# Second attention of a two-layer block: readout added to the turned rows in PSUM, rows scaled by the softmax sum

## The chip, the cores and the metric

The kernel runs on all 8 cores of one Trainium2 chip. Each core computes one of the eight batch entries, 128 rows of 256 features, and no core talks to another. The time is that of the slowest core, in microseconds on the device (us), as the median of several runs.

## What is computed

The reference is a block of four steps on x, each of which adds something computed from the normalised rows. The change lies in the third step and its seam to the fourth:

```python
x = x + attention_0(layernorm(x), ctx)        # 16 heads
x = x + experts_0(layernorm(x))               # 16 routed experts, top 4, and a shared one
# third step: attention of the rows over the 128 context rows, one head, no projections
scores = where(mask, layernorm(x) @ mem.T / sqrt(256), -1e30)
attn = softmax(scores)
x = x + where(any(mask), attn @ mem, 0)
# fourth step
h = layernorm(x)
p = softmax(h @ gate_w.T); top 8 of 32 experts, normalised to a sum of 1
x = x + sum over experts of p * ((silu(h @ w_gate) * (h @ w_up)) @ w_down)
```

## The kernel before

Every engine has a program of its own, written out by hand in `program`; the engines meet only through semaphores (`wait_ge`, `then_inc`). Nothing reorders: what stands first in an engine's queue runs first. `link` on DVE makes the next DVE instruction wait for the one it wraps.

Both feed-forward layers are cut into groups of 512 hidden units, seven groups in the first layer and six in the second. For a group PE runs `front` (two blocks of matmuls, gate and up, six matmuls of 512 columns each: the rows and the weights are both split into a high and a low part, `hT_hi`, `hT_lo`, `w_hi`, `w_lo`), ACT takes silu of the gate, DVE multiplies by the up part and the expert's share (`gated`), PE turns the result (`turn_units`), ACT copies it to SBUF (`units_out`), and PE runs `down`, which adds into one PSUM bank. The weights come in by DMA, and ACT, DVE and POOL split them ahead of time.

Between the layers stands the second attention. PE turns the rows x (`turn(2, x)`) into `ps_turn`, DVE copies them to `hT`, PE computes the masked scores in `ps[4]`, DVE takes their maximum, ACT takes exp into `att` and the sum of each row into `rcol[:, 1:2]`. PE turns `att`, DVE copies it to `attT`, and PE multiplies it with `mem_c` (the context less the mean of each row) and with `mem`. DVE makes `h`, the rows less their mean plus the readout over the softmax sum; PE turns h (`turn(3, h)`); ACT (`features`, L429) copies the turned rows to `hT_hi`, DVE (`features`, L584) makes `hT_lo`, and the second layer's `experts` begin with `front`. The rows are not scaled by their deviation before the matmuls: `rstd[:, 3:4]`, made by `moments(3, ...)`, `root(3)` on ACT and `by_deviation(3)`, is put in later, in the router (L597, L616) and in silu (L444).

`stay_warm(n)` on PE runs n matmuls of zeros into `ps[7]`, which nobody reads; they fill PE's waits. `preload_act_table` on ACT loads the table of a function (Sqrt, Exp, Silu) ahead of its use; it stands in ACT's queue like any other instruction.

The lines of the seam: L476 exp, L478 the load of the Sqrt table, L662 to L674 DVE's part, L938 to L955 PE's part.

Of the kernel before, what the change touches and what calls it, by code (L numbers as in the profile page):

```python
# [13 lines left out]
ALU = mybir.AluOpType  # L14
ACT = mybir.ActivationFunctionType
# [7 lines left out]
P = 128  # L23
D = 256
KT = D // P
# [5 lines left out]
ROW_MASK, ROW_MAX, ROW_FAR = 24, 25, 26  # L31
NEG_Q, NEG_K, FAR = 2048.0, 2048.0, 2.0 ** 20
EPS = 1e-5
MASKED, LEAST, TINY = 1.6e31, -1e30, 1e-30

E0, K0, I0, SH = 16, 4, 176, 704
E1, K1, I1 = 32, 8, 96
# [13 lines left out]
WARM_NORM, WARM_SPLIT, WARM_COPY, WARM_EXP = (7, 2, 1), 2, 1, 2  # L51
# [79 lines left out]
def program(nc, a, out):  # L131
    with ExitStack() as ctx:
        def sb(name, shape, dt=F32):
            return ctx.enter_context(nc.sbuf_tensor(name, shape, dt))
# [9 lines left out]
        x = sb("x", [P, D])  # L144
        mem = sb("mem", [P, D])
        mem_c = sb("mem_c", [P, D])
        memT = sb("memT", [P, KT, P])
        h = sb("h", [P, D])
# [11 lines left out]
        valid = sb("valid", [P, 1])  # L160
# [20 lines left out]
        rstd = sb("rstd", [P, 4])  # L181
        hT = sb("hT", [P, KT, P])
        hT_hi = sb("hT_hi", [P, KT, P], F32R)
        hT_lo = sb("hT_lo", [P, KT, P], F32R)
        rout = sb("rout", [P, 6, E1 + 8])
        rcol = sb("rcol", [P, 8])
        top8 = sb("top8", [P, 8])
        by_scale = sb("by_scale", [P, 2])
        att = sb("att", [P, P])
        attT = sb("attT", [P, P])  # L190
# [3 lines left out]
        ident = late[:, AT_IDENT:AT_IDENT + P]  # L194
# [7 lines left out]
        ps = [ctx.enter_context(nc.psum_tensor(f"ps{i}", [P, UNITS], F32)) for i in range(8)]  # L202
# [4 lines left out]
        ps_turn, ps_logits = ps[2][:, 0:D], ps[2][:, D:D + E1]  # L207
# [10 lines left out]
        names = ("proj", "high", "low", "filled", "stacked", "v_done", "v_ready", "s1", "max", "q2_built", "q2_ready", "s2", "exp", "pv", "half_copied", "sums", "gathered", "by_sum", "spread")  # L218
        A = {n: sem("a_" + n) for n in names}
        names = ("stat", "root", "normed", "turned")  # L220
        N = [{n: sem(f"n{i}_{n}") for n in names} for i in range(4)]
        names = ("hT_hi", "hT_lo", "logits", "shift", "sg_in", "expd", "comb", "x_added")
        R = [{n: sem(f"r{i}_{n}") for n in names} for i in range(2)]
        names = ("mem_c", "mem_turned", "memT", "x_added", "hT", "scores", "top", "exp", "pT", "pT_copied", "read", "mask")
        B = {n: sem("b_" + n) for n in names}
        hi_done, lo_done = {w: sem("hi_" + w) for w in "AV"}, {w: sem("lo_" + w) for w in "VP"}
        names = ("g", "silu", "u", "gated", "turned", "copied", "down")
# [134 lines left out]
        def _(act):  # L362
# [48 lines left out]
            for i in range(HEADS + LAG):  # L411
                m = i - LAG
# [11 lines left out]
            copy_half(1)  # L424
            act.preload_act_table(ACT.Sqrt)

            def features(i, f):
                act.wait_ge(N[i]["turned"], 1)
                act.activation(hT_hi[:, :, :], ps_turn.rearrange("p (k n) -> p k n", k=KT), ACT.Copy).then_inc(f["hT_hi"], 1)  # L429

            def router(layer, f):
# [20 lines left out]
            def experts(first, last):  # L452
# [3 lines left out]
                for j in range(first, last + 1):  # L456
                    units_out(j)
                    if j + 2 <= last:
# [1 line left out]
                        silu(j + 2)  # L460
                        high.until(j + LEAD + 1)

            features(1, R[0])
            root(1)
            act.preload_act_table(ACT.Exp)
            high.until(AHEAD_HIGH)
# [8 lines left out]
            act.wait_ge(B["top"], 1)  # L475
            act.activation(att[:, :], ps[4][:, 0:P], ACT.Exp, bias=rcol[:, 0:1], scale=by_scale[:, 0:1],  # L476
                           accum_out=rcol[:, 1:2]).then_inc(B["exp"], 1)
            act.preload_act_table(ACT.Sqrt)  # L478
            features(3, R[1])
            root(3)  # L480
            act.preload_act_table(ACT.Exp)
            router(1, R[1])
# [4 lines left out]
        def _(dve):  # L487
# [3 lines left out]
            def moments(i, rows):  # L491
                link(dve.bn_stats(stats[:, :], rows[:, :]))
                dve.bn_aggr(mv[:, :], stats[:, :]).then_inc(N[i]["stat"], 1)

            def by_deviation(i):

                dve.wait_ge(N[i]["root"], 1)
                link(dve.reciprocal(rstd[:, i:i + 1], rstd[:, i:i + 1]))
# [83 lines left out]
            def features(i, f):  # L582
                dve.wait_ge(f["hT_hi"], 1)
                dve.tensor_tensor(hT_lo[:, :, :], ps_turn.rearrange("p (k n) -> p k n", k=KT), hT_hi[:, :, :].bitcast(F32),  # L584
                                  ALU.subtract).then_inc(f["hT_lo"], 1)

            def router(layer, f):

                r = rstd[:, 2 * layer + 1:2 * layer + 2]
                e, top = (E0, E1)[layer], (K0, K1)[layer]  # L590
                pad = 8 - top
                sh, ex, pr, left, cu, cb = (rout[:, j, 0:e + pad] for j in range(6))
                if pad:
                    link.aside(dve.memset(pr[:, e:e + pad], -1.0))
                dve.wait_ge(f["logits"], 1)
                link(dve.tensor_reduce(rcol[:, 0:1], ps_logits[:, 0:e], AX, ALU.max, negate=True))
                dve.tensor_scalar(sh[:, 0:e], ps_logits[:, 0:e], rcol[:, 0:1], r, ALU.add, ALU.mult).then_inc(f["shift"], 1)  # L597
                if layer == 0:
                    dve.tensor_scalar(rcol[:, 3:4], ps_logits[:, E0:E0 + 1], r, None, ALU.mult).then_inc(f["sg_in"], 1)
                dve.wait_ge(f["expd"], 1)  # L600
                link(dve.reciprocal(rcol[:, 1:2], rcol[:, 1:2]))
                link(dve.tensor_scalar(pr[:, 0:e], ex[:, 0:e], rcol[:, 1:2], None, ALU.mult))
                link(dve.max(top8[:, :], pr[:, 0:e]))
                if pad:
                    link(dve.memset(top8[:, top:8], -1.0))
                link(dve.match_replace(left, top8[:, :], pr, 0.0))
                link(dve.scalar_tensor_tensor(cu[:, 0:e], pr[:, 0:e], 1.0, left[:, 0:e], ALU.mult, ALU.subtract,
                                              accum_out=rcol[:, 2:3]))
                link(dve.tensor_scalar(rcol[:, 2:3], rcol[:, 2:3], 1e-9, None, ALU.max))
                link(dve.reciprocal(rcol[:, 2:3], rcol[:, 2:3]))  # L610
                if layer == 0:
                    dve.wait_ge(f["expd"], 2)
                    link(dve.tensor_scalar(rcol[:, 4:5], rcol[:, 4:5], 1.0, None, ALU.add))
                    link(dve.reciprocal(rcol[:, 4:5], rcol[:, 4:5]))
                    link.aside(dve.tensor_scalar(comb[:, E0:E0 + 1], rcol[:, 4:5], r, None, ALU.mult))
                link(dve.tensor_scalar(cb[:, 0:e], cu[:, 0:e], rcol[:, 2:3], r, ALU.mult, ALU.mult))  # L616
# [43 lines left out]
            link(dve.tensor_reduce(rcol[:, 2:3], ps[4][:, 0:P], AX, ALU.max))  # L660

            dve.scalar_tensor_tensor(rcol[:, 0:1], rcol[:, 2:3], LEAST, by_scale[:, 1:2], ALU.max, ALU.mult).then_inc(B["top"], 1)  # L662
            dve.wait_ge(B["pT"], 1)
            dve.tensor_copy(attT[:, :], ps[5][:, 0:P]).then_inc(B["pT_copied"], 1)
            link(dve.tensor_scalar(rcol[:, 1:2], rcol[:, 1:2], TINY, None, ALU.max))
            link(dve.reciprocal(rcol[:, 3:4], rcol[:, 1:2]))
            link(dve.tensor_tensor(rcol[:, 3:4], rcol[:, 3:4], valid[:, :], ALU.mult))

            dve.wait_ge(B["read"], 1)
            dve.scalar_tensor_tensor(h[:, :], ps[4][:, 0:D], rcol[:, 3:4], h[:, :], ALU.mult, ALU.add).then_inc(N[3]["normed"], 1)  # L670
            dve.wait_ge(N[3]["normed"], 1)
            moments(3, h)
            dve.wait_ge(B["read"], 2)
            link(dve.scalar_tensor_tensor(x[:, :], ps[5][:, D:2 * D], rcol[:, 3:4], x[:, :], ALU.mult, ALU.add))  # L674
            features(3, R[1])
            by_deviation(3)
            router(1, R[1])
            experts(G0, GROUPS - 1, 1).then_inc(R[1]["x_added"], 1)

        @block.tensor  # L680
        def _(pe):
            def stay_warm(n, bank=7):

                for _ in range(n):
                    pe.matmul(ps[bank][:, :], zeros[:, 0:P], zeros[:, :], start=True, stop=True)  # L685
# [163 lines left out]
            def turn(i, rows):  # L849

                for k in range(KT):
                    m = pe.transpose(ps_turn[:, k * P:(k + 1) * P], rows[:, k * P:(k + 1) * P], ident)  # L852
                m.then_inc(N[i]["turned"], 1)
# [81 lines left out]
            stay_warm(WARM_COPY)  # L935
            pe.wait_ge(B["memT"], 1)
            pe.wait_ge(B["mask"], 1)
            pe.wait_ge(B["hT"], 1)  # L938
            o = ps[4][:, 0:P]
            pe.matmul(o, ones_row[:, :], mask1[:, :], start=True, stop=False)  # L940
            for k in range(KT):
                m = pe.matmul(o, hT[:, k, :], memT[:, k, :], start=False, stop=(k == KT - 1))
            m.then_inc(B["scores"], 1)
# [1 line left out]
            pe.wait_ge(B["exp"], 1)  # L945
            pe.transpose(ps[5][:, 0:P], att[:, :], ident).then_inc(B["pT"], 1)
            stay_warm(WARM_COPY)
            pe.wait_ge(B["pT_copied"], 1)
            pe.matmul(ps[4][:, 0:D], attT[:, :], mem_c[:, :], start=True, stop=True).then_inc(B["read"], 1)
            pe.matmul(ps[5][:, D:2 * D], attT[:, :], mem[:, :], start=True, stop=True).then_inc(B["read"], 1)  # L950

            stay_warm(WARM_NORM[2])
            pe.wait_ge(N[3]["normed"], 1)
            turn(3, h)
            stay_warm(WARM_SPLIT)  # L955
            experts(G0, GROUPS - 1, 1)


# [91 lines left out]
```

## Time and profile before

| what | us |
|---|---|
| median of 3 runs | 121.13 (120.97 to 121.28) |
| the profiled execution | 120.99 |
| span of its slowest core (core 4) | 119.2 (all cores 118.7 to 119.2) |
| TensorE busy | 112.4, 94% of the span |
| VectorE busy | 75.4, 63% |
| ScalarE busy | 70.4, 59% |
| GpSimd busy | 33.4, 28% |

A busy share is a mean over the whole program; the rows further down are those of single stretches. The page's view of the chain follows the work that ended last from its end back to what released it. Times in a timeline are counted from the span's start. PE stands for the matmuls and PEld for the loads of their weights, which run beside them. An fp32 matmul that is no turn shows as two passes, each with its own weight load, so two such matmuls have four rows.

### The profile page before, as it was taken

Reading aid. Unit: us, or ns where it says so; the run is one execution under the profiler, and the core shown is the slowest. Engines: PE = TensorE matmul, PEld = TensorE weight load, DVE = VectorE, ACT = ScalarE, POOL = GpSimd, SP = SyncE. Lnnn points to the kernel's source line nnn. Section 1 sums busy time; section 2 is a strip of 40 time slices with the busy share of each in tenths; the row PEclk is TensorE's granted clock in tenths of the full one; section 3 lists DMA queues with packets and bytes.
Section 4 is the critical chain, followed back from the end, with each engine's and each line's share of the span. In section 5 each row is a group of like instructions: output and inputs, shape, how many; then the busy total and the mean of one; then the engine's idle time right before and its main releaser. Section 6 shows DMA issues by size and latency. Waiting matters only on the chain.

```text
span 119.2 us, 1876 instructions; the slowest of 8 cores (118.7 to 119.2 us)
## 1 busy us (share of the span) xinstructions
PE 112.4 (94%) x612; PEld 78.9 (66%) x612; DVE 75.4 (63%) x197; ACT 70.4 (59%) x127; POOL 33.4 (28%) x41
## 2 busy tenths in 40 slices
PE   6999999999999889999999999996999999999990
PEld 2535466536355548888888899842588888888880
DVE  0564477545799474899986596574828997540401
ACT  4059518183766539949959567678549899132210
POOL 8510920344444000043224042140000499300000
PEclk9999999999999999999999999999999999999999
DMA  3899967999994002810999999999980000000001
GB/s 103 164 302 312 308 160 216 344 366 349 335 352 164 0 3 78 231 43 0 287 231 296 257 316 309 307 333 334 337 334 16 0 0 3 0 5 0 0 0 44
DMA packets 6785, 21.57 MB, mean 181 GB/s; under 512 B 884, under 2 KB 1784, under 8 KB 6776
## 3 DMA queue, kind: packets, MB, share of 16 engines
q1 hardware_dynamic: 6632, 21.32, 57.1%
q10 hardware_dynamic: 144, 0.13, 0.4%
q8 instruction: 5, 0.08, 0.3%
q14 instruction: 4, 0.03, 0.1%
HBM read 21.32 MB, written 0.13 MB: 180 GB/s over the span
## 4 chain that ended last, share of the span: by engine, by line
PE 90%; DVE 5%; issue 1%; ACT 0%; DVEq 0%
PE ps L885 30%; PE ps L906 19%; PE ps L685 13%; PE ps L731 7%; PE ps L895 5%; PE ps L763 4%; PE ps L746 2%; PE ps L699 2%; DVE neg_max L521 1%; PE ps L776 1%; PE ps L852 1%; PE ps L789 1%; PE ps L791 1%; DVE x L638 1%; PE ps L845 1%
## 5 line engine op out<-in xcount | busy, mean ns | idle before, releaser
L289 POOL TENSOR_TENSOR w_lo<-raw,w_hi 128x512 fp32r<-128x512 f32 x19 | 29.0, 1535 | 66.9 <-ACT w_hi L363 65.4
L363 ACT ACTIVATE w_hi<-raw 128x512 fp32r<-128x512 f32 x48 | 27.6, 623 | 0.0
L289 DVE TENSOR_TENSOR w_lo<-raw,w_hi 128x512 fp32r<-128x512 f32 x33 | 25.4, 813 | 3.0 <-ACT w_hi L363 2.8
L906 PE MATMUL ps<-w_down,unitT 128*128 128x256 f32 (+1 forms) x104 | 24.5, 380 | 0.0
L685 PE MATMUL ps<-zeros 128*128 128x512 bf16 x71 | 22.3, 414 | 1.3 <-DVE zeros L535 1.2
L625 DVE SCALAR_TENSOR_TENSOR arena<-arena,rout,ps 128x96 f32<-128x96 f32 (+12 forms) x59 | 15.2, 325 | 11.0 <-ACT arena L444 10.2
L906 PEld LDWEIGHTS ps<-w_down,unitT 128*128 128x128 f32 (+1 forms) x104 | 18.8, 190 | 2.4 <-issue 0.3
L885 PE MATMUL ps<-w_hi,hT_hi 128*128 128x512 f32 (+1 forms) x52 | 17.9, 426 | 0.1
L521 DVE TENSOR_REDUCE neg_max<-ps 128x2 f32<-128x512 f32 x16 | 11.1, 693 | 9.4 <-PE ps L731 9.4
L885 PE MATMUL ps<-w_lo,hT_hi 128*128 128x512 f32 (+1 forms) x52 | 16.1, 391 | 0.0
L885 PE MATMUL ps<-w_hi,hT_lo 128*128 128x512 f32 (+1 forms) x52 | 16.0, 389 | 0.0
L444 ACT ACTIVATE arena<-ps,rstd 128x512 f32<-128x512 f32 (+1 forms) x13 | 8.7, 683 | 9.7 <-PE ps L885 9.6
L395 ACT ACTIVATE arena<-ps 128x512 f32<-128x512 f32 x16 | 8.9, 596 | 6.5 <-PE ps L731 6.5
L450 ACT ACTIVATE unitT<-ps 128x512 f32<-128x512 f32 x13 | 7.8, 597 | 7.6 <-PE ps L895 7.3
L685 PEld LDWEIGHTS ps<-zeros 128*128 128x128 bf16 x71 | 5.6, 104 | 8.8 <-issue 4.7
L885 PEld LDWEIGHTS ps<-w_hi,hT_lo 128*128 128x128 f32 x52 | 9.8, 188 | 2.1
L885 PEld LDWEIGHTS ps<-w_lo,hT_hi 128*128 128x128 f32 x52 | 9.8, 188 | 2.1
L885 PEld LDWEIGHTS ps<-w_hi,hT_hi 128*128 128x128 f32 x52 | 9.3, 189 | 2.4 <-ACT hT_hi L429 1.1
L731 PE MATMUL ps<-k_st,q_st 32*128 32x256 f32 x32 | 7.9, 326 | 0.5 <-DVE neg_max L521 0.5
L731 PEld LDWEIGHTS ps<-k_st,q_st 32*128 32x128 f32 x32 | 4.7, 182 | 5.2 <-issue 3.5
L895 PE MATMUL ps<-late,arena 128*128 128x128 f32 (+1 forms) x52 | 7.8, 272 | 0.0
L895 PEld LDWEIGHTS ps<-late,arena 128*128 128x128 f32 (+1 forms) x52 | 6.4, 140 | 1.6
(149 smaller groups left out, 108.2 us busy)
## 6 DMA issues: line engine op xcount, KB each, us to landing
raw<-in_weights SPq DMA_DIRECT2D x26, 512.0 KB, 8.2
w_down<-in_weights SPq DMA_DIRECT2D x13, 512.0 KB, 9.8
late<-in_late SPq DMA_DIRECT2D x1, 242.0 KB, 3.5
gather<-in_gather SPq DMA_DIRECT2D x1, 144.0 KB, 10.7
proj<-in_proj ACTq DMA_DIRECT2D x1, 131.0 KB, 2.8
x<-in_x SPq DMA_DIRECT2D x1, 128.0 KB, 2.6
mem<-in_mem SPq DMA_DIRECT2D x1, 128.0 KB, 2.6
out_x<-x SPq DMA_DIRECT2D x1, 128.0 KB, 1.9
```

The lines of the kernel that those rows point to most:

```text
L289: eng.tensor_tensor(piece("lo", j, p), piece("raw", j, p), piece("hi", j, p).bitcast(F32), ALU.subtract).then_inc(lo_done[who], 1)
L363: high = Splitter(act, "A", lambda o, i: act.activation(o, i, ACT.Copy))
L395: act.activation(prob[:, i % PROBS, :], ps_exp(i)[:, :], ACT.Exp, scale=float(HD) ** -0.5).then_inc(A["exp"], 1)
L444: act.activation(gate[:, j % 2, 0:n], ps[j % 2][:, 0:n], ACT.Silu, scale=rstd[:, layer:layer + 1]).then_inc(F["silu"], 1)
L450: act.activation(unitT[:, j % 2, :], ps[6 + j % 2][:, :], ACT.Copy).then_inc(F["copied"], 1)
L521: dve.tensor_reduce(neg_max[:, c % 2, :, g * SLOT + ROW_MAX], ps[4 + i % 2][:, :].rearrange("p (t s) -> p t s", t=KT), AX, ALU.max, negate ...
L625: ins = dve.scalar_tensor_tensor(unit[:, j % 2, at:end], gate[:, j % 2, at:end], comb[:, e:e + 1], ps[4 + j % 2][:, at:end], ALU.mult, ALU ...
L685: pe.matmul(ps[bank][:, :], zeros[:, 0:P], zeros[:, :], start=True, stop=True)
L731: m = pe.matmul(o, lhs, rhs, start=True, stop=True)
L885: m = pe.matmul(o, rows_part[:, k, :], weights_part[:, slot, b, k * UNITS:k * UNITS + n], start=(i == 0), stop=(i == len(steps) - 1))
L895: m = pe.transpose(ps[6 + j % 2][0:n, c * P:(c + 1) * P], unit[:, j % 2, c * P:c * P + n], ident)
L906: m = pe.matmul(ps_acc, unitT[0:n, j % 2, u], w_down[0:n, j % DOWN_RING, w], start=(j == first and c == 0), stop=(j == last and c == chunk ...
```

## The change

PE no longer turns the finished rows h. DVE scales h (still without the readout) by the row's softmax sum, at least 0.5 (`weight`); PE turns the scaled rows by a matmul against the identity into `ps_turn`, and adds the readout, not divided by the sum, onto them in the same place: `mem_c` against `attT`, half by half. What lies in `ps_turn` is then the turned h times the softmax sum, and the division goes into `rstd[:, 3:4]`, which is multiplied by `weight[:, 1:2]`, the sum's reciprocal. `valid` (0 where a batch entry has no valid context row) is put in while `attT` is copied; this copy is ACT's now, ahead of the load of the Sqrt table. The readout that goes into x is computed behind the turned rows, in `ps[7]`. DVE updates x behind `hT_lo`, and the moments are taken of x instead of h. Three fillers of zeros go. The wait for `hT` on PE now stands behind the mask row's matmul.

```diff
-MASKED, LEAST, TINY = 1.6e31, -1e30, 1e-30
+MASKED, LEAST, LEAST_WEIGHT = 1.6e31, -1e30, 0.5
...
+        weight = sb("weight", [P, 2])
...
-        names = ("mem_c", "mem_turned", "memT", "x_added", "hT", "scores", "top", "exp", "pT", "pT_copied", "read", "mask")
+        names = ("mem_c", "mem_turned", "memT", "x_added", "hT", "scores", "top", "exp", "pT", "pT_copied", "scaled", "read", "hT_built", "mask")
...
-            def features(i, f):
-                act.wait_ge(N[i]["turned"], 1)
+            def features(turned, f):
+                act.wait_ge(turned, 1)
...
-            features(1, R[0])
+            features(N[1]["turned"], R[0])
...
+            act.wait_ge(B["pT"], 1)
+            act.activation(attT[:, :], ps[5][:, 0:P], ACT.Copy, scale=valid[:, 0:1]).then_inc(B["pT_copied"], 1)
-            features(3, R[1])
+            features(B["hT_built"], R[1])
...
             link(dve.tensor_reduce(rcol[:, 2:3], ps[4][:, 0:P], AX, ALU.max))
 
             dve.scalar_tensor_tensor(rcol[:, 0:1], rcol[:, 2:3], LEAST, by_scale[:, 1:2], ALU.max, ALU.mult).then_inc(B["top"], 1)
-            dve.wait_ge(B["pT"], 1)
-            dve.tensor_copy(attT[:, :], ps[5][:, 0:P]).then_inc(B["pT_copied"], 1)
-            link(dve.tensor_scalar(rcol[:, 1:2], rcol[:, 1:2], TINY, None, ALU.max))
-            link(dve.reciprocal(rcol[:, 3:4], rcol[:, 1:2]))
-            link(dve.tensor_tensor(rcol[:, 3:4], rcol[:, 3:4], valid[:, :], ALU.mult))
-
+            dve.wait_ge(B["exp"], 1)
+            link(dve.tensor_scalar(weight[:, 0:1], rcol[:, 1:2], LEAST_WEIGHT, None, ALU.max))
+            dve.tensor_scalar(h[:, :], h[:, :], weight[:, 0:1], None, ALU.mult).then_inc(B["scaled"], 1)
+            link(dve.reciprocal(weight[:, 1:2], weight[:, 0:1]))
+
+            dve.wait_ge(B["hT_built"], 1)
+            features(3, R[1])
             dve.wait_ge(B["read"], 1)
-            dve.scalar_tensor_tensor(h[:, :], ps[4][:, 0:D], rcol[:, 3:4], h[:, :], ALU.mult, ALU.add).then_inc(N[3]["normed"], 1)
-            dve.wait_ge(N[3]["normed"], 1)
-            moments(3, h)
-            dve.wait_ge(B["read"], 2)
-            link(dve.scalar_tensor_tensor(x[:, :], ps[5][:, D:2 * D], rcol[:, 3:4], x[:, :], ALU.mult, ALU.add))
-            features(3, R[1])
+            link(dve.scalar_tensor_tensor(x[:, :], ps[7][:, 0:D], weight[:, 1:2], x[:, :], ALU.mult, ALU.add))
+            moments(3, x)
             by_deviation(3)
+            link(dve.tensor_scalar(rstd[:, 3:4], rstd[:, 3:4], weight[:, 1:2], None, ALU.mult))
             router(1, R[1])
             experts(G0, GROUPS - 1, 1).then_inc(R[1]["x_added"], 1)
 
...
             stay_warm(WARM_COPY)
             pe.wait_ge(B["memT"], 1)
             pe.wait_ge(B["mask"], 1)
-            pe.wait_ge(B["hT"], 1)
             o = ps[4][:, 0:P]
             pe.matmul(o, ones_row[:, :], mask1[:, :], start=True, stop=False)
+            pe.wait_ge(B["hT"], 1)
             for k in range(KT):
                 m = pe.matmul(o, hT[:, k, :], memT[:, k, :], start=False, stop=(k == KT - 1))
             m.then_inc(B["scores"], 1)
...
             pe.wait_ge(B["exp"], 1)
             pe.transpose(ps[5][:, 0:P], att[:, :], ident).then_inc(B["pT"], 1)
             stay_warm(WARM_COPY)
+            pe.wait_ge(B["scaled"], 1)
+            for k in range(KT):
+                pe.matmul(ps_turn[:, k * P:(k + 1) * P], h[:, k * P:(k + 1) * P], ident, start=(k == 0), stop=False,
+                          skip_group_check=True)
             pe.wait_ge(B["pT_copied"], 1)
-            pe.matmul(ps[4][:, 0:D], attT[:, :], mem_c[:, :], start=True, stop=True).then_inc(B["read"], 1)
-            pe.matmul(ps[5][:, D:2 * D], attT[:, :], mem[:, :], start=True, stop=True).then_inc(B["read"], 1)
-
-            stay_warm(WARM_NORM[2])
-            pe.wait_ge(N[3]["normed"], 1)
-            turn(3, h)
-            stay_warm(WARM_SPLIT)
+            for k in range(KT):
+                m = pe.matmul(ps_turn[:, k * P:(k + 1) * P], mem_c[:, k * P:(k + 1) * P], attT[:, :], start=False, stop=(k == KT - 1),
+                              skip_group_check=True)
+            m.then_inc(B["hT_built"], 1)
+            pe.matmul(ps[7][:, 0:D], attT[:, :], mem[:, :], start=True, stop=True).then_inc(B["read"], 1)
             experts(G0, GROUPS - 1, 1)
 
 
```

In the lists of the queues below, a row is one instruction or several of one kind: line, operation, output<-inputs, shape, and the semaphores that it waits for. The first is ACT's queue from the first expert layer's last weight pieces (L363) to the second layer's router exp (L434), before:

```order
L363 ACTIVATE w_hi<-raw 128x512 [waits ld_w3_1] x2
L472 ACT_TABLE_LOAD
L368 ACTIVATE rstd<-mv 128x1 [waits n2_stat]
L474 ACT_TABLE_LOAD
L476 ACTIVATE att,rcol<-ps,rcol,by_scale 128x128 [waits b_top]
L478 ACT_TABLE_LOAD
L429 ACTIVATE hT_hi<-ps 128x256 [waits n3_turned]
L368 ACTIVATE rstd<-mv 128x1 [waits n3_stat]
L481 ACT_TABLE_LOAD
L434 ACTIVATE rout,rcol<-rout 128x32 [waits r1_shift]
```

The same queue in the changed kernel, whose line numbers are a few higher:

```order
L364 ACTIVATE w_hi<-raw 128x512 [waits ld_w3_1] x2
L473 ACT_TABLE_LOAD
L369 ACTIVATE rstd<-mv 128x1 [waits n2_stat]
L475 ACT_TABLE_LOAD
L477 ACTIVATE att,rcol<-ps,rcol,by_scale 128x128 [waits b_top]
L480 ACTIVATE attT<-ps,valid 128x128 [waits b_pT]
L481 ACT_TABLE_LOAD
L430 ACTIVATE hT_hi<-ps 128x256 [waits b_hT_built]
L369 ACTIVATE rstd<-mv 128x1 [waits n3_stat]
L484 ACT_TABLE_LOAD
L435 ACTIVATE rout,rcol<-rout 128x32 [waits r1_shift]
```

The copy of attT, which waits for the turned att, has come in between exp and the load of the Sqrt table.

PE's queue from the score matmuls to the first expert matmul, before (a row of `ps<-zeros` is a filler):

```order
L940 MATMUL ps<-mask,ones_row 128x128 [waits b_hT,b_mask,b_memT]
L942 MATMUL ps<-memT,hT 128x128 x2
L685 MATMUL ps<-zeros 128x512 x2
L946 MATMUL ps<-late,att 128x128 [waits b_exp]
L685 MATMUL ps<-zeros 128x512
L949 MATMUL ps<-mem_c,attT 128x256 [waits b_pT_copied]
L950 MATMUL ps<-mem,attT 128x256
L685 MATMUL ps<-zeros 128x512
L852 MATMUL ps<-late,h 128x128 [waits n3_normed]
L852 MATMUL ps<-late,h 128x128
L685 MATMUL ps<-zeros 128x512 x2
L885 MATMUL ps<-w_hi,hT_hi 128x512 [waits lo_V,lo_P,hi_V,f_silu,hi_A,r1_hT_hi]
```

And in the changed kernel:

```order
L940 MATMUL ps<-mask,ones_row 128x128 [waits b_mask,b_memT]
L943 MATMUL ps<-memT,hT 128x128 [waits b_hT]
L943 MATMUL ps<-memT,hT 128x128
L686 MATMUL ps<-zeros 128x512 x2
L947 MATMUL ps<-late,att 128x128 [waits b_exp]
L686 MATMUL ps<-zeros 128x512
L951 MATMUL ps<-late,h 128x128 [waits b_scaled]
L951 MATMUL ps<-late,h 128x128
L955 MATMUL ps<-attT,mem_c 128x128 [waits b_pT_copied]
L955 MATMUL ps<-attT,mem_c 128x128
L958 MATMUL ps<-mem,attT 128x256
L886 MATMUL ps<-w_hi,hT_hi 128x512 [waits lo_V,lo_P,hi_V,f_silu,hi_A,r1_hT_hi]
```

The turn of h now comes before the readout and waits for the scaled rows alone; the readout for x is the last work ahead of the experts, and no filler stands behind the one that follows the turn of att.

DVE's queue from the row maximum to the router's first operation, before:

```order
L662 SCALAR_TENSOR_TENSOR rcol<-rcol,by_scale 128x1 [waits dve_chain]
L664 COPY attT<-ps 128x128 [waits b_pT]
L665 TENSOR_SCALAR rcol<-rcol 128x1
L666 RECIPROCAL rcol<-rcol 128x1 [waits dve_chain]
L667 TENSOR_TENSOR rcol<-rcol,valid 128x1 [waits dve_chain]
L670 SCALAR_TENSOR_TENSOR h<-ps,rcol,h 128x256 [waits b_read,dve_chain]
L492 BN_STATS stats<-h 128x6 [waits n3_normed]
L493 BN_AGGR mv<-stats 128x2 [waits dve_chain]
L674 SCALAR_TENSOR_TENSOR x<-ps,rcol,x 128x256 [waits b_read]
L584 TENSOR_TENSOR hT_lo<-ps,hT_hi 128x256 [waits r1_hT_hi,dve_chain]
L498 RECIPROCAL rstd<-rstd 128x1 [waits n3_root]
L596 TENSOR_REDUCE rcol<-ps 128x1 [waits r1_logits,dve_chain]
```

And in the changed kernel:

```order
L665 SCALAR_TENSOR_TENSOR rcol<-rcol,by_scale 128x1 [waits dve_chain]
L667 TENSOR_SCALAR weight<-rcol 128x1 [waits b_exp]
L668 TENSOR_SCALAR h<-h,weight 128x256 [waits dve_chain]
L669 RECIPROCAL weight<-weight 128x1
L587 TENSOR_TENSOR hT_lo<-ps,hT_hi 128x256 [waits r1_hT_hi,b_hT_built,dve_chain]
L674 SCALAR_TENSOR_TENSOR x<-ps,weight,x 128x256 [waits b_read]
L495 BN_STATS stats<-x 128x6 [waits dve_chain]
L496 BN_AGGR mv<-stats 128x2 [waits dve_chain]
L501 RECIPROCAL rstd<-rstd 128x1 [waits n3_root]
L677 TENSOR_SCALAR rstd<-rstd,weight 128x1 [waits dve_chain]
L599 TENSOR_REDUCE rcol<-ps 128x1 [waits r1_logits,dve_chain]
```

The update of x and the moments have moved from ahead of hT_lo to behind it.

## Rows read from the trace of the kernel before

**Rows 1.** The profile's page: shares of the chain; granted TensorE clock in 40 slices.

```profile
PEclk9999999999999999999999999999999999999999
...
PE 90%; DVE 5%; issue 1%; ACT 0%; DVEq 0%
```

**Rows 2.** Busy us of the engines over six stretches from 86.0 to 116.4.

```profile
sum 30.40, PE 30.40 PEld 25.47 DVE 16.47 ACT 16.48 POOL 8.40; mean PE 5.07 PEld 4.25 DVE 2.75 ACT 2.75 POOL 1.40
```

**Rows 3.** Timeline around the scores: start us, us, engine, line, operation, [idle before <-releaser].

```profile
80.31 0.39 DVE L654 COPY hT<-ps 128x256 f32<-128x256 f32 x1
...
80.64 1.28 ACT L474 ACT_TABLE_LOAD   x1
...
80.81 0.09 PEld L940 LDWEIGHTS ps<-mask,ones_row 1*128 1x128 bf16 x1 [0.78 <-issue]
...
80.98 0.71 PE L942 MATMUL ps<-memT,hT 128*128 128x128 f32 x4
80.98 0.34 DVE L502 TENSOR_SCALAR h<-x,mv 128x256 f32<-128x256 f32 x1
```

**Rows 4.** Timeline from exp to the first expert matmul.

```profile
82.33 0.46 ACT L476 ACTIVATE att<-ps,rcol,by_scale 128x128 f32<-128x128 f32 x1 [0.40 <-DVE rcol L662]
...
82.89 1.28 ACT L478 ACT_TABLE_LOAD   x1
...
82.93 0.33 PE L946 MATMUL ps<-late,att 128*128 128x128 f32 x1 [0.81 <-ACT att L476]
...
83.30 0.29 DVE L664 COPY attT<-ps 128x128 f32<-128x128 f32 x1 [1.00 <-PE ps L946]
...
84.45 0.48 DVE L670 SCALAR_TENSOR_TENSOR h<-ps,rcol,h 128x256 f32<-128x256 f32 x1 [0.41 <-PE ps L949]
...
84.99 0.44 PE L852 MATMUL ps<-late,h 128*128 128x128 f32 x2
...
85.46 0.38 ACT L429 ACTIVATE hT_hi<-ps 128x256 fp32r<-128x256 f32 x1 [1.29 <-PE ps L852]
...
85.90 0.30 PEld L885 LDWEIGHTS ps<-w_hi,hT_hi 128*128 128x128 f32 x2 [0.54 <-ACT hT_hi L429]
```

**Rows 5.** Durations on ACT by line: ns min/median/max, first and last start.

```profile
L379 ACT ACTIVATE k_st<-ps,proj x2: 460/466/473, 8.1 to 11.6; 128x256 fp32r<-128x256 f32 x2
...
L450 ACT ACTIVATE unitT<-ps x13: 593/597/600, 52.3 to 113.0; 128x512 f32<-128x512 f32 x13
```

**Rows 6.** Passes of the two matmuls against the identity in the first attention, likewise.

```profile
L845 PE MATMUL ps<-late,by_sum_rows x4: 275/275/377, 40.6 to 41.0; 128*128 128x128 f32 x4
```

**Rows 7.** Timeline of what runs beside and behind hT_hi, up to the first turned units.

```profile
84.97 0.43 DVE L492 BATCH_NORM_STATS2 stats<-h 128x6 f32<-128x256 f32 x1
...
85.53 0.45 DVE L674 SCALAR_TENSOR_TENSOR x<-ps,rcol,x 128x256 f32<-128x256 f32 x1
85.74 0.19 ACT L368 ACTIVATE rstd<-mv 128x1 f32<-128x1 f32 x1
...
86.02 0.42 DVE L584 TENSOR_TENSOR hT_lo<-ps,hT_hi 128x256 fp32r<-128x256 f32 x1
...
86.36 0.15 DVE L498 RECIPROCAL rstd<-rstd 128x1 f32<-128x1 f32 x1
...
88.25 0.19 DVE L596 TENSOR_REDUCE rcol<-ps 128x1 f32<-128x32 f32 x1 [1.74 <-PE ps L868]
...
88.82 0.23 ACT L434 ACTIVATE rout<-rout 128x32 f32<-128x32 f32 x1 [1.58 <-DVE rout L597]
...
89.16 1.28 ACT L483 ACT_TABLE_LOAD   x1
...
90.46 1.29 ACT L444 ACTIVATE arena<-ps,rstd 128x512 f32<-128x512 f32 x2
...
91.24 2.66 DVE L625 SCALAR_TENSOR_TENSOR arena<-arena,rout,ps 128x96 f32<-128x96 f32 x12
...
93.36 0.59 PEld L895 LDWEIGHTS ps<-late,arena 128*128 128x128 f32 x4
```

## Prediction

> **What bounds the kernel now.** I read the chain by engine first, then the stretches, then the instructions around the second attention in order of time. The chain lies on PE for 90% of the span [rows 1]. From 86.0 us to 116.4 us, the expert groups of the second feed-forward layer, PE has work in 30.40 of 30.40 us [rows 2], so nothing fed to PE there comes late and the end moves one for one with the moment at which that stretch begins. It begins at 85.90, when ACT has written hT_hi, and PE waited 0.54 us for it [rows 4]. Ahead of it stands the second attention, where each engine waits for the one before: hT copied at 80.70, the score matmuls, the row maximum on DVE, exp on ACT, the turn of att on PE, the copy of attT on DVE, the readout matmul, h on DVE, the turn of h, hT_hi on ACT [rows 3, 4]. The fillers of zeros on PE lie in the waits. The change is about this chain alone, so I price it from hT (80.70) to the first expert matmul (85.90).
>
> **Scores.** L940 (mask row) used to wait for hT although it doesn't read it; now it runs ahead of that wait. Its weight load began at 80.81 and the two score matmuls at 80.98 [rows 3]. Without it they can begin at 80.81 at the latest and 80.75 at best (0.05 us after hT, as L946 stands behind exp in rows 4): a gain of 0.17 to 0.23 us, and I take 0.20 (bounds 0.10 and 0.25). ACT covers it: the Exp table is there at 80.64 + 1.28 = 81.92, and exp, which began at 82.33, now begins at 82.13. ACT's exp with its accumulator read ended at 82.88, where the next load starts at 82.89 [rows 4]; now 82.69.
>
> **From exp to hT_hi.** Removed from the chain: the copy of attT by DVE (0.29), the readout's 256 columns into another bank, the scaling and adding of h (0.48) and the turn of h (0.44) [rows 4]. In their place there are two routes, and the later one counts.
>
> *ACT's route.* The copy of attT is now ACT's, and stands in ACT's queue ahead of the load of the Sqrt table. That load used to start at once behind exp, at 82.89, and had ended at 84.17, long before hT_hi was asked for at 85.46 [rows 4]: it was hidden under the turn, the copy, the readout and h. Now it starts only when the copy is done. Turn of att 82.73 to 83.06 (0.33). Copy from 83.09: 128 columns from PSUM with a scale per row. Copies without one take 0.597 for 512 columns [rows 5] and 0.383 for 256 (hT_hi, 0.38 in rows 4), so 0.28 for 128. An operand per row adds 0.466 - 0.383 = 0.08 [rows 5]: 0.36. The bounds are 0.28 (it costs nothing) and 0.46 (exp on 128 columns, which has two). I take 0.36: the copy ends at 83.45. Load 83.47 to 84.75. hT_hi 84.77 to 85.15, PE's first expert matmul at 85.21 (0.06 behind, as 85.84 to 85.90 in rows 4).
>
> *PE's route.* DVE takes the softmax sum at 82.72, its floor 0.15 (the small operation L498 in rows 7), 0.04 for the link, the scaling of h 0.34 (like L502 in rows 3; 0.48 like L670 at most): rows ready at 83.25. The filler behind the turn of att is over by then. PE then runs two matmuls of h against the identity and two of mem_c on attT. Each such matmul is two passes; four passes in a row took 0.71 us in L942 [rows 3], and L845, a matmul against the same identity, has passes of 0.275 that begin some 0.13 apart [rows 6]. Eight passes from 83.30 are 7 x 0.13 + 0.28 = 1.2 us and end near 84.5; attT is there from 83.5, when the first four are not through yet. So hT could be read at about 84.5, 0.25 us before the table is there. The table load is the late one, and PE's route has 0.25 us of cover; without that cover each late us costs one.
>
> The readout for x (one more matmul on PE behind) and the waits of DVE for hT_built hold nothing: DVE's queue has only work of this kind behind that wait.
>
> So the start of the experts moves from 85.90 to 85.21: a gain of 0.69 us, of which 0.20 are the scores' and 0.49 the rest. With the bounds 0.28 and 0.46 of the copy and those of the scores it is 0.49 to 0.82.
>
> **What is moved behind hT_hi.** DVE now updates x (0.45), takes the moments and, after root on ACT, the reciprocal and one more multiply, all behind hT_lo. In rows 7 the moments begin at 84.97 and root ends at 85.93: 0.96 us. Counted from hT_hi's end 85.15: hT_lo to 85.61 (0.42), x to 86.10, moments and root to 87.07, reciprocal and multiply to 87.43. The logits are asked for at 88.25 before [rows 7], now 87.56: the scale is ready in time. ACT's load of the Exp table follows root: 87.08 to 88.36. The router's exp began at 88.82, which is 88.13 after the shift; it now waits for the table until 88.38, so 0.25 us of the gain is lost on this side branch. Behind it the Silu table, silu (90.46 before) and gated (91.24 before; six of its twelve pieces, 1.33 us, belong to the first group, so 92.57) all move by 0.44 only. PE turns the first units at 93.36 [rows 7] and now asks at 92.67; the units are there at 92.13. Cover before: 0.79 us; after: 0.54 us. So this costs nothing on the path, and would cost only beyond 0.54 us.
>
> **The sum.** The profiled execution took 120.99 us, of which the slowest core's span is 119.2 and 1.8 lie around it. 120.99 - 0.69 = 120.30. The median is 121.13, 0.14 above, and I give the time against it: 121.13 - 0.69 = 120.44 us, 0.57% less. What can be told from no change is about 0.3%, or 0.36 us.
>
> **Rivals.**
>
> *The table gets in the way doubly (slower).* Only the mechanism in rows: should ACT stand still behind the late load for as long again (1.28 us), hT_hi would begin at 86.05 and PE at 86.49, 0.59 later than before: 121.72. It decides from 0.69 us of such standing. Against it: the Silu load runs from 89.16 to 90.44 and silu begins at 90.46 [rows 7], 0.02 behind. The Trainium skill, "ScalarE: Activation LUTs", section "What ACT_TABLE_LOAD costs", has just this rule: about 1.38 us of drain come on top of the load's 1.28 at each switch of sets. The trace shows the load's 1.283 and no drain behind it; by the page the sum would be an estimate of 121.8. Chance 0.04.
>
> *PE's passes end last.* If the eight passes that add up in one bank go one behind the other, 0.275 us each [rows 6], they end at 83.30 + 2.20 = 85.50 and PE starts its experts at about 86.0: 121.2. If they go at 0.18 (0.71 for four) and the scaling of h takes 0.48, they end at 84.9 and the time is 120.6. For it: no row shows eight such passes in a row. Against it: L942 adds into one place and is no slower than L845. Middle 120.9, chance 0.12.
>
> *The table is not in the way.* If the load runs beside the copy or the wait, PE's route counts: hT_hi at 84.52, PE at 84.96, a gain of 0.94: 120.2. Against it: every load here begins when the instruction before it has ended. Chance 0.06.
>
> *PE's clock falls (slower).* Three fillers of zeros go (one ahead of the turn of h, two behind), and PE will wait some 0.4 us for hT_hi with nothing to do. At the lower of the two levels, 1.2 GHz, work takes twice its time: 1.05 us of expert work at that level eat the gain and 0.36 more, which is where slower begins; the first front and router alone, 85.90 to about 88.0, would make 121.13 + 2.1 - 0.69 = 122.5. Against it: the clock's row shows 9 in all slices, also where PE was busy six tenths [rows 1], and the gaps of 0.5 to 0.8 us in this chain didn't lower it. The Trainium skill, "TensorE: Matmul & The Clock Gate", section "What's actually happening", has the slow level as the default that activity releases; nothing here was slow. Chance 0.05.
>
> *The gain is given back later.* If router and gated come 0.54 + 0.69 us later than I think, or another feeder of PE has less cover than I see, the start of the experts is early and the end is not: 121.1. PE's full stretch speaks against it. Chance 0.03.
>
> **How the numbers follow.** Forecast 0.70, with a range of its own of 120.2 to 120.8 (the bounds above and 0.1 of scatter). Over all cases 120.0 to 120.9 holds the forecast, the table out of the way and half of the late passes: 0.82. Faster: 0.69 of the forecast, 0.06 of the free table and 0.05 of the late passes, 0.80. Within 0.3%: 0.07 of the late passes, 0.03 given back and 0.01 of the forecast, 0.11. Slower: 0.09, the clock and the standing table.
>
> **What would show it.** In the profile after: score matmuls 0.2 us nearer to hT; ACT's Sqrt load directly behind the copy of attT and hT_hi directly behind that load, with PE idle ahead of it though its passes are over; first expert matmul 2.5 us behind the end of exp instead of 3.0; router's exp waiting for its table; PE full from there to the end. I am wrong if hT_hi waits for PE rather than for the table, if PE gets gaps at the first turn of units, or if the clock's row falls.

## The result and the profile after

The changed kernel takes 120.28 us (median of 4, 120.16 to 120.40), the kernel before 121.08 beside it: a ratio of 0.9932 with a 95% interval of 0.9915 to 0.9949, 0.8 us less. The forecast was 120.44. Counts of executions further down leave out the few in a slower state, in which a core had a mean clock under 0.98. The profiled execution took 120.40 with a span of 118.5 on its slowest core, against 120.99 and 119.2.

The view of the chain in order of time shows the whole of it on the slowest core (start us, us, what):

```profile
80.48 0.32 DVE hT L657
80.80 0.04 issue
80.84 0.73 PE ps L943 x4
...
82.19 0.56 ACT att L477 x2
82.75 0.04 issue
82.79 0.34 PE ps L947
83.13 0.02 issue
83.16 0.37 ACT attT L480
83.53 0.02 issue
83.54 1.28 ACT L481
84.83 0.01 issue
84.84 0.39 ACT hT_hi L430
85.23 0.04 issue
85.27 1.65 PE ps L886 x6
```

Three pieces are to be seen. The score matmuls now follow hT by 0.04 us; before, the mask row stood between them and the first pass came 0.28 us after hT [rows 3]. Behind exp the chain no longer goes through PE's readout and DVE's h, but stays on ACT: copy of attT, table load, hT_hi. And the longest piece of it ahead of the experts is the load, L481, 1.28 us; PE's eight passes, which hT_hi needs too, run beside it and are over sooner, as the next rows show. Cores reach this stage at slightly different times, so I count from the sum x at the end of the first layer (DVE's add: 79.29 before on core 4, 79.38 here on core 0): 85.90 - 79.29 = 6.61 us to the first expert matmul before, 85.27 - 79.38 = 5.89 now. That is 0.72 us less, and every core of each profile gives the same two numbers to 0.02.

What PE and DVE did meanwhile, in the timeline of the same core, answers to [rows 4, 7] (start us, us, engine, line, operation, and the idle time before it):

```profile
82.96 0.35 DVE L668 TENSOR_SCALAR h<-h,weight 128x256 f32<-128x256 f32 x1
...
83.37 0.71 PE L951 MATMUL ps<-late,h 128*128 128x128 f32 x4
...
83.92 0.61 PE L955 MATMUL ps<-attT,mem_c 128*128 128x128 f32 x4
...
85.35 0.42 DVE L587 TENSOR_TENSOR hT_lo<-ps,hT_hi 128x256 fp32r<-128x256 f32 x1 [1.97 <-ACT hT_hi L430]
...
86.89 0.20 ACT L369 ACTIVATE rstd<-mv 128x1 f32<-128x1 f32 x1 [1.67 <-DVE mv L496]
...
87.11 1.28 ACT L484 ACT_TABLE_LOAD   x1
...
88.40 0.23 ACT L435 ACTIVATE rout<-rout 128x32 f32<-128x32 f32 x1
...
90.04 1.27 ACT L445 ACTIVATE arena<-ps,rstd 128x512 f32<-128x512 f32 x2
...
90.81 2.66 DVE L628 SCALAR_TENSOR_TENSOR arena<-arena,rout,ps 128x96 f32<-128x96 f32 x12
...
92.68 0.59 PEld L896 LDWEIGHTS ps<-late,arena 128*128 128x128 f32 x4
```

The eight passes end at 83.92 + 0.61 = 84.53, 0.31 us before hT_hi begins: they are not what it waits for. The router's exp begins at 88.40, straight behind its table; the branch behind x is later against the experts than before (silu 4.77 us behind the first expert matmul, 4.56 before), and still PE doesn't wait for it. From the first expert matmul to the last add it takes 115.74 - 85.27 = 30.47 us (116.44 - 85.90 = 30.54 before), so the whole of the 0.7 us arrives at the end.

### The profile page after: what moved, and what is told of

The parts are those of the page before. It is cut to its first block, busy times and chain, and to the rows that moved or that the text cites. A ratio compares the mean times of both kernels' runs of the same rounds, so it can differ in the third digit from the quotient of the medians.

```text
span 118.5 us, 1877 instructions; the slowest of 8 cores (117.6 to 118.5 us)
## 1 busy us (share of the span) xinstructions
PE 111.9 (94%) x613; PEld 78.9 (67%) x613; DVE 75.4 (64%) x196; ACT 70.9 (60%) x128; POOL 33.6 (28%) x41
## 4 chain that ended last, share of the span: by engine, by line
PE 89%; DVE 5%; ACT 2%; issue 1%; DVEq 0%
PE ps L886 31%; PE ps L907 19%; PE ps L686 13%; PE ps L732 7%; PE ps L896 5%; PE ps L764 4%; PE ps L747 2%; PE ps L700 2%; DVE neg_max L524 1%; ACT L481 1%; PE ps L777 1%; PE ps L792 1%; PE ps L790 1%; DVE x L641 1%; PE ps L943 1%
## 5 line engine op out<-in xcount | busy, mean ns | idle before, releaser
L686 PE MATMUL ps<-zeros 128*128 128x512 bf16 x68 | 21.4, 416 | 1.3 <-DVE zeros L538 1.2
```

## The experiments

The theory: 0.2 us of the gain are the moved wait, 0.5 the shorter way behind exp, and the table load limits the second; the branch of x lies beside the experts. The rivals are that PE's passes are the late ones, that the branch is on the path, and that the clock hangs on the fillers. Times are medians, with the kernel before on the same chip beside them.

**The moved wait alone, and everything but the moved wait.** First the edit to the kernel before, whose opposite was made to the changed one:

```diff
-            pe.wait_ge(B["hT"], 1)
             o = ps[4][:, 0:P]
             pe.matmul(o, ones_row[:, :], mask1[:, :], start=True, stop=False)
+            pe.wait_ge(B["hT"], 1)
```

> The kernel before with the wait for hT put behind the mask row's matmul and nothing else. Theory: the score matmuls follow hT 0.2 us earlier and all behind them moves along: 121.08 - 0.2 = 120.9 us. Rival (the mask row's matmul lay beside the wait for hT): no change, 121.1.

> The changed kernel with the wait for hT ahead of the mask row's matmul again. Theory: 0.2 us of the gain go, 120.28 + 0.2 = 120.5 us; 0.5 to 0.6 stay, which are the chain's behind exp. Rival (the mask row's matmul is hidden): 120.3.

Measured: 120.74 us for the wait alone, 120.62 for the change without it. In the traces the way from the add to the first expert matmul is 6.38 us with the wait alone (6.61 before: 0.23 less) and 6.12 without it (5.89: 0.23 more), on the cores at the full clock. So the split is 0.23 and 0.49, and the rival that the mask row was hidden is out. But the times don't add up to the traces: beside the 121.30 of the kernel before in those runs, the wait alone brought 0.5 us (ratio 0.9956, 0.9940 to 0.9972). Where the other 0.3 us come from is shown further down.

**The copy of attT on DVE, the load straight behind exp.**

```diff
-            act.wait_ge(B["pT"], 1)
-            act.activation(attT[:, :], ps[5][:, 0:P], ACT.Copy, scale=valid[:, 0:1]).then_inc(B["pT_copied"], 1)
...
             dve.tensor_scalar(h[:, :], h[:, :], weight[:, 0:1], None, ALU.mult).then_inc(B["scaled"], 1)
+            dve.wait_ge(B["pT"], 1)
+            dve.tensor_scalar(attT[:, :], ps[5][:, 0:P], valid[:, 0:1], None, ALU.mult).then_inc(B["pT_copied"], 1)
```

> The changed kernel with the copy of attT on DVE, behind the scaling of h; on ACT the Sqrt load follows exp at once. Theory (the load is what hT_hi waits for): the load ends some 0.8 us before it is asked for, hT_hi follows PE's eight passes, 0.25 to 0.3 us earlier than now: 120.0 us. Rival (PE's passes end last anyway): 120.3. Rival (the copy, now behind h on DVE, comes too late for the passes of mem_c): above 120.3.

Measured: 120.01 us, ratio to the kernel before 0.9892 (0.9875 to 0.9909). Its timeline:

```profile
82.73 1.28 ACT L479 ACT_TABLE_LOAD   x1
...
83.20 0.34 DVE L668 TENSOR_SCALAR attT<-ps,valid 128x128 f32<-128x128 f32 x1
...
83.89 0.61 PE L955 MATMUL ps<-attT,mem_c 128*128 128x128 f32 x4
...
84.53 0.38 ACT L430 ACTIVATE hT_hi<-ps 128x256 fp32r<-128x256 f32 x1 [0.53 <-PE ps L955]
```

The load is over at 84.01 and ACT waits 0.53 us for PE. Counted from the add, hT_hi begins 0.28 us earlier than in the changed kernel, and the experts after 5.62 us, 0.27 earlier. The load was the late one, PE's route was next, at the distance that the prediction had given it.

**Two loads in place of one, in either kernel.**

```diff
+            act.preload_act_table(ACT.Silu)
             act.preload_act_table(ACT.Sqrt)
```

> The changed kernel with a second table load (Silu) ahead of the Sqrt load behind the copy of attT. Theory (the load is on the path in full): + 1.28 us, 121.56. Rival (PE's passes are last, with the load just ahead of them): + 1.0, 121.3. Rival (a load costs ACT more than its 1.28): + 2.6, 122.9.

> The kernel before with a second table load (Silu) ahead of the Sqrt load behind exp. Theory: there the load had 1.29 us of idle time behind it, so a second one of 1.28 us just fits: + 0.0 to 0.05, 121.1 us. Rival (a load on ACT costs its 1.28 us wherever it stands): 122.4.

Measured: 121.55 us in the changed kernel, 1.27 more than its 120.28; from the add to the first expert matmul it is 7.18 us in the trace (5.89). In the kernel before no change: ratio 0.9994, 0.9979 to 1.0008. ACT's queue in the timeline, the changed kernel's first, then the one before:

```profile
83.47 1.28 ACT L481 ACT_TABLE_LOAD   x1
84.76 1.28 ACT L482 ACT_TABLE_LOAD   x1
86.05 0.38 ACT L430 ACTIVATE hT_hi<-ps 128x256 fp32r<-128x256 f32 x1
```

```profile
82.87 1.28 ACT L478 ACT_TABLE_LOAD   x1
84.16 1.28 ACT L479 ACT_TABLE_LOAD   x1
85.45 0.38 ACT L429 ACTIVATE hT_hi<-ps 128x256 fp32r<-128x256 f32 x1
```

The same instruction costs nothing in one kernel and its full 1.28 us in the other: the change moved it from under a wait onto the path. hT_hi begins 0.01 behind the second load. The Trainium skill ("ScalarE: Activation LUTs", section "What ACT_TABLE_LOAD costs") adds some 1.38 us of drain to each switch; the load's 1.28 agrees, and a drain doesn't show in these rows.

**The branch of x.** One run puts the update of x ahead of hT_lo, one puts three more bn_stats, results unused, ahead of the moments.

```diff
             dve.wait_ge(B["hT_built"], 1)
-            features(3, R[1])
             dve.wait_ge(B["read"], 1)
             link(dve.scalar_tensor_tensor(x[:, :], ps[7][:, 0:D], weight[:, 1:2], x[:, :], ALU.mult, ALU.add))
+            features(3, R[1])
```

> The changed kernel with DVE's update of x ahead of hT_lo instead of behind it. Theory: DVE is idle there until hT_hi is done, the update fits in that wait, hT_lo is still in time for PE's fifth matmul, and the moments, root and router come 0.3 to 0.45 us earlier on a branch that has 0.54 us of cover anyway: no change, 120.3 us. Rival (the moved branch already holds the experts up): 119.9 to 120.0.

> The changed kernel with three more bn_stats of x ahead of the moments (1.4 us on DVE behind hT_lo, results thrown away). Theory: 0.54 us of it are covered, PE waits at the first turn of units for the rest: + 0.8 to 0.9 us, 121.1 to 121.2. Rival (the branch is on the path already): + 1.4, 121.7. Rival (it has far more cover): 120.3.

Measured: 120.24 us, no change, with x first, though silu then begins at 89.79 instead of 90.04. With 1.38 us more on the branch: 121.27, 0.99 more, so some 0.4 us of it were covered. PE now waits at three places, in the timeline of the slowest core:

```profile
91.39 1.27 ACT L445 ACTIVATE arena<-ps,rstd 128x512 f32<-128x512 f32 x2
...
92.22 0.70 PE L889 MATMUL ps<-w_hi,hT_hi 128*128 128x512 f32 x2 [0.55 <-ACT arena L445]
...
93.59 0.45 PEld L899 LDWEIGHTS ps<-late,arena 128*128 128x128 f32 x4 [0.18 <-DVE arena L628]
...
99.21 0.30 PEld L889 LDWEIGHTS ps<-w_hi,hT_hi 128*128 128x128 f32 x2 [0.42 <-ACT w_hi L364]
```

The first is for the first silu, with which the third group's matmuls can take over its bank. The second is for the first units to turn, the place that the prediction named. The third is for weights that ACT, whose queue the lengthened branch has made late, has still to split. Counted from the first expert matmul, and against the same instructions of the changed kernel, PE's matmuls behind these waits begin 0.70, 0.80 and 0.98 us later, the same on every core to 0.03. Of the 1.38 us each place thus covers what is left: 0.68 at the silu, 0.58 at the turn (0.54 forecast), and only 0.40 at the weights, for which the prediction had no term.

**No fillers.** The four that the changed kernel still has between the turn of x and the readout are taken out.

> The changed kernel without the four fillers of zeros that it still has between the turn of x and the readout (one behind the turn of x, two behind the scores, one behind the turn of att). Theory: they lie in PE's waits, no change, 120.3 us. Rival (the clock hangs on them): granted clock under 1 in the experts that follow and 0.4 us or more on top, 120.7 and above.

Measured: 120.95 us as the median of all twelve, from 120.25 up. The execution at 120.25 had every core at the full clock; of 80 cores 40 had a mean granted clock of 0.986. Core 0 of the profiled execution is one of them, here by stretches (length of the stretch, busy us of PE, PEld, DVE, ACT and POOL with their instructions, granted clock, DMA's share and GB/s):

```profile
80.00:81.00 1.00, 0.71 (x4) 0.52 (x4) 0.72 (x6) 0.99 (x1) 0.00 (x0) 1.00 0.97 340
81.00:82.00 1.00, 0.00 (x0) 0.00 (x0) 0.39 (x2) 0.83 (x3) 0.00 (x0) 1.00 1.09 328
82.00:83.00 1.00, 0.69 (x4) 0.50 (x5) 0.58 (x3) 0.56 (x3) 0.00 (x0) 1.00 0.93 320
83.00:84.00 1.00, 1.00 (x8) 1.00 (x7) 0.00 (x0) 1.00 (x1) 0.00 (x0) 0.50 1.04 344
84.00:85.00 1.00, 1.00 (x5) 0.66 (x4) 0.04 (x1) 0.48 (x2) 0.00 (x0) 0.50 0.96 340
85.00:86.00 1.00, 1.00 (x4) 0.81 (x4) 0.97 (x3) 0.00 (x0) 0.00 (x0) 0.50 1.09 320
86.00:87.00 1.00, 1.00 (x5) 0.81 (x4) 0.66 (x4) 0.49 (x2) 0.00 (x0) 0.80 0.94 340
```

After a stretch with little on PE the clock is at the lower level, 1.2 GHz, in the slices from 83 to 86 and in part of the next: the turn of h, the readout and the first experts. My theory said that the fillers only lie in waits; the rival was right here.

**One filler more in the kernel before.** That leaves the 0.3 us that the moved wait brought beyond its trace. The runs list the mean clock of every core, and the kernel before has cores at 0.986 too. The clock of each core, in these executions:

| kernel | cores at 0.986 | median us |
|---|---|---|
| before | 81 of 528 | 121.0 without such a core, 121.3 with one or more |
| before, wait moved | 0 of 40 | 120.74 |
| before, two loads | 14 of 96 | 120.95 without, 121.43 with |
| changed | 0 of 32 | 120.28 |
| changed, wait put back | 8 of 96 | 120.57 without, 120.74 with |
| changed, x first | 0 of 48 | 120.24 |
| changed, long branch | 0 of 96 | 121.27 |
| changed, copy on DVE | 0 of 32 | 120.01 |
| changed, two loads | 0 of 88 | 121.55 |
| changed, no fillers | 40 of 80 | 120.25 without, 120.94 with |

To tell the moved work from the moved wait, this run leaves the wait and adds a filler in the same gap:

```diff
             turn(2, x)
-            stay_warm(WARM_COPY)
+            stay_warm(WARM_COPY + 1)
```

> The kernel before with one more filler of zeros behind the turn of x, where PE waits 0.42 us for hT. In the runs so far the kernel before had cores at a mean granted clock of 0.986 in most executions, 121.3 us then and 121.0 without; with the mask row's matmul moved into this wait there was none. Theory (the clock falls to 1.2 GHz because PE is idle too much between the turn of x and exp, and any work there holds it): no core at 0.986 or hardly one, 121.0 us in all executions. Rival (the clock hangs on something else, or on chance): cores at 0.986 as often as before, 121.3.

Measured: no core of 80 at 0.986 (15 of 120 in the kernel before beside it), 120.94 us, all executions between 120.81 and 121.12; ratio 0.9973, 0.9959 to 0.9986. So one matmul of zeros more in the wait for hT was enough to hold the clock, and the mask row's matmul, moved into that wait, does the same in the changed kernel as long as the other fillers stay.

**A version beyond both.** With the copy on DVE, PE's passes and hT_hi are the chain. Here the second half of the turned rows has a bank of its own, and ACT copies the first half while PE works on the second (further lines do the same for hT_lo, and PE's first expert matmul waits for the first half alone):

```diff
-            features(B["hT_built"], R[1])
+            for k in range(KT):
+                act.wait_ge(B["hT_built"], k + 1)
+                act.activation(hT_hi[:, k, :], part_at(k), ACT.Copy).then_inc(R[1]["hT_hi"], 1)
```

> The kernel with the copy of attT on DVE, and hT_hi in two halves: the second half of the turned rows in a bank of its own, ACT copies the first half while PE still adds to the second, the expert matmuls begin when the first half is there. Theory (PE's passes and the copy to hT_hi are now the chain): the first half is built 0.25 us earlier and its copy takes 0.28 in place of 0.38: 0.3 us less than with the copy on DVE alone, 119.7. Rival (the second half is what PE waits for, one matmul later): 119.9 to 120.0.

Measured: 119.62 us, ratio 0.9866 (0.9848 to 0.9885) to the kernel before.

```profile
83.83 0.61 PE L964 MATMUL ps<-attT,mem_c 128*128 128x128 f32 x4
...
84.26 0.50 ACT L485 ACTIVATE hT_hi<-ps 128x128 fp32r<-128x128 f32 x2 [0.30 <-PE ps L964]
...
84.59 0.75 PE L895 MATMUL ps<-w_hi,hT_hi 128*128 128x512 f32 x2
```

hT_hi begins while PE's last passes run, and the first expert matmul comes 5.29 us after the add (84.59 - 79.30), 0.33 less than with the copy on DVE alone.

## Where the prediction held and where it didn't

- *Scores, 0.20 us.* The traces show 0.23, the upper end of the two values worked out.
- *From exp to the experts, 0.49 us.* 0.72 - 0.23 = 0.49. The copy on ACT took 0.37 (0.36 forecast), the load began 0.01 behind it, hT_hi 0.02 behind the load.
- *The load is the late one, PE's route has 0.25 us of cover.* Shown by the run with the copy on DVE: 0.27 came back. The eight passes took 1.16 us from 83.37 (1.2 forecast).
- *The branch of x costs nothing on the path, cover 0.54 us at the first turn of units.* The router's exp came at 88.40 (88.38 forecast), the first units were there at 90.81 + 1.33 = 92.14 and asked for at 92.68, 0.54 us later, and no wait arose. But that place was not the one that decides: with the branch lengthened, PE met it first at the silu that the third group waits for, and lost most at the weights that ACT splits later, where 0.40 us are covered. I had looked at one consumer of the branch, and not at those ahead of it and behind it in PE's queue.
- *The clock.* This is the step that failed. The text says that the gaps of 0.5 to 0.8 us in this chain didn't lower the clock; that was one execution. In the later runs 50 of 66 executions of the kernel before had at least one core at 0.986. The sign was wrong too: the rival asked whether the three fillers taken out would let the clock fall, and without them none of 32 cores fell, while the moved mask row fills a gap and keeps it from falling. That this hardly touched the forecast time is luck: the four executions of the kernel before beside the result (120.97 to 121.28) have a median of 121.08, near the 121.0 of executions without a core at 0.986, which were only 16 of the 66. 121.0 - 120.3 = 0.7 is the chain, as summed. From a usual 121.3 the same sum would have given 120.6, 0.3 above the result; against such an execution the change brings 1.0.

## What to carry to other kernels

A table load, or any fixed piece that was hidden under a wait, has to be priced again as soon as something is put ahead of it in its queue: here shortening the chain made the load its longest link, and the engine that takes over the copy should have been the one without a load behind it. An instruction that doesn't need the awaited data belongs ahead of the wait, and on PE such work in a gap also held the clock here. One profiled execution at the full clock doesn't show that a gap is harmless; the clocks of all cores in many executions do. Where a branch is said to have cover, follow it to each of its consumers in the queue, not to the most obvious one alone.

## What the runs showed of the hardware

The clock of single cores falls in a gap that others pass unharmed, in the same program and the same execution. In the run of the kernel before with two loads, core 5 was one of two at 0.986, and core 4 beside it at 0.998 had the full clock through this stage. PE on core 5 in the timeline:

```profile
80.88 0.59 PE L686 MATMUL ps<-zeros 128*128 128x512 bf16 x2
82.28 0.33 PE L947 MATMUL ps<-late,att 128*128 128x128 f32 x1 [0.80 <-ACT att L476]
82.44 0.38 PE L686 MATMUL ps<-zeros 128*128 128x512 bf16 x1
82.99 1.22 PE L950 MATMUL ps<-mem_c,attT 128*128 128x256 f32 x2 [0.17 <-DVE attT L665]
...
86.39 0.73 PE L886 MATMUL ps<-w_hi,hT_hi 128*128 128x512 f32 x2
```

The readout takes 1.22 us in place of 0.70, and the experts begin 7.76 us after the add (78.63) instead of 6.63. That is 1.13 us on this core, but it had been 0.63 ahead of core 4 at the add, and its span is 0.4 longer (119.4 against 119.0), which fits the 0.3 to 0.5 us by which the medians of such executions are longer. The cores that fell had ended the first layer early (78.5 to 78.6 here against 78.9 to 79.3), but in the run with the wait put back two cores as early (1 and 3) kept their clock; what decides which core falls stays open.
